# The opening of a macaron transformer block: order of the loads, identity multiplies on TensorE, and finer waits in the first feed-forward

**Profiler page.** The page is one execution under the profiler, slowest core; times in us unless marked ns, Lnnn a source line. Parts: engine busy times, 40 slices in busy tenths (PEclk is TensorE's granted clock), DMA queues, the critical chain, the costliest instruction groups (busy, mean ns, idle before and its releaser), DMA issues.

```text
span 420.9 us, 8244 instructions
## 1 busy us (share of the span) xinstructions
PE 402.2 (96%) x2865; PEld 307.0 (73%) x2865; DVE 300.5 (71%) x1010; ACT 296.3 (70%) x815; POOL 210.4 (50%) x298
## 2 busy tenths in 40 slices
PE   2899987999999999999999999999999999999995
PEld 1687865776777778777678876777777776779783
DVE  5786488888988856998885588788766998454211
ACT  2475686788888855887885588888765889724462
POOL 5262227675776634767564555666643865511000
PEclk9999998999999999999999999999999999999999
DMA  8971520001000000010000001000000000001511
GB/s 232 252 224 64 160 90 2 2 2 51 2 2 0 2 2 1 2 51 0 2 3 0 2 2 51 2 2 0 2 2 0 2 2 2 0 2 50 150 50 51
DMA packets 24084, 15.95 MB, mean 38 GB/s; under 512 B 7086, under 2 KB 20844, under 8 KB 24044
## 3 DMA queue, kind: packets, MB, share of 16 engines
q1 hardware_dynamic: 23334, 15.10, 13.1%
q10 hardware_dynamic: 710, 0.34, 0.3%
HBM read 12.29 MB, written 1.05 MB: 32 GB/s over the span
## 4 chain that ended last, share of the span: by engine, by line
PE 86%; DVE 7%; ACT 5%; DMA 1%; issue 0%; POOL 0%; DVEq 0%
PE bank L974 16%; PE bank L958 15%; PE bank L945 14%; PE bank L983 7%; PE bank L862 7%; PE bank L873 7%; PE bank L804 6%; PE bank L805 5%; PE bank L806 5%; ACT prob L506 3%; PE bank L811 3%; PE bank L848 2%; PE bank L906 2%; DVE prob L702 1%; DVE probT L718 1%; DMA x_res<-in_L_attn_resid_stream 1%
## 5 line engine op out<-in xcount | busy, mean ns | idle before, releaser
L391 POOL TENSOR_TENSOR prob<-prob,row_rec 128x128 f32<-128x128 f32 (+3 forms) x256 | 177.2, 724 | 132.8 <-DVE row_rec L709 132.6
L506 ACT ACTIVATE prob<-prob,neg_max 128x128 f32<-128x128 f32 (+3 forms) x256 | 140.2, 549 | 52.0 <-DVE neg_max L702 52.0
L702 DVE CUSTOM_DVE_ANT_0 prob<-bank,mask 128x128 f32<-128x128 f32 (+3 forms) x256 | 109.3, 483 | 13.5 <-PE bank L945 13.1
L958 PE MATMUL bank<-ident,prob 128*128 128x128 f32 x640 | 86.4, 275 | 2.5 <-DVE probT L718 2.1
L958 PEld LDWEIGHTS bank<-ident,prob 128*128 128x128 f32 x640 | 75.4, 141 | 16.0 <-DVE probT L718 2.7
L974 PE MATMUL bank<-probT,v_sb 128*64 128x256 f32 (+3 forms) x512 | 76.0, 439 | 0.0
L718 DVE COPY probT<-bank 128x512 f32<-128x512 f32 (+1 forms) x96 | 56.4, 595 | 24.2 <-PE bank L958 21.8
L974 PEld LDWEIGHTS bank<-probT,v_sb 128*64 128x64 f32 x512 | 33.9, 136 | 42.8 <-issue 38.2
L516 ACT COPY probT<-bank 128x512 f32<-128x512 f32 (+1 forms) x96 | 48.4, 511 | 16.4 <-PE bank L958 14.4
L506 ACT ACTIVATION_READ_ACCUMULATOR prob<-prob,neg_max 128x1 f32 x256 | 47.9, 187 | 0.0
L945 PE MATMUL bank<-k_hi,q_lo 64*128 64x128 f32 (+3 forms) x256 | 45.2, 347 | 0.6 <-DVE probT L718 0.4
(11 more groups left out here) (68 smaller groups left out, 555.4 us busy)
## 6 DMA issues: line engine op xcount, KB each, us to landing
w_sb<-in_L_ffn_w SPq DMA_DIRECT2D x32, 256.0 KB, 4.1
xcur_hi<-xT_hi SPq DMA_DIRECT2D x4, 256.0 KB, 2.3
xcur_lo<-xT_lo SPq DMA_DIRECT2D x4, 256.0 KB, 2.5
out_x<-x_res SPq DMA_DIRECT2D x4, 256.0 KB, 2.4
x_res<-in_L_attn_resid_stream SPq DMA_DIRECT2D x3, 256.0 KB, 4.5
probT<-in_L_attn_W_q SPq DMA_DIRECT2D x1, 512.0 KB, 7.6
probT<-in_L_attn_W_k SPq DMA_DIRECT2D x1, 512.0 KB, 9.2
probT<-in_L_attn_W_v SPq DMA_DIRECT2D x1, 512.0 KB, 8.2
```

The costliest lines, as they stand in the source:

```text
L391: pool.tensor_tensor(chunk, chunk, row_rec[:, p % 2, s:s + 1].broadcast_to([P, P * (qi + 1)]), ALU.mult).then_inc(prob_ready, 1)
L506: act.activation(chunk, chunk, ACT.Exp, bias=neg_max[:, p % 2, s:s + 1], scale=-1.0, accum_out=row_sum[:, p % 2, s:s + 1]).then_inc(exp_do ...
L702: dve.tensor_tensor_reduce(prob[:, p % 2, h, Q_AT[qi]:Q_AT[qi] + w], src, mask[:, S - w:S], -SCALE, BIG, ALU.add, ALU.min, neg_max[:, p % ...
L958: ins = pe.transpose(bank[:, at + (qi - key) * P:at + (qi - key + 1) * P], prob[:, p % 2, h, Q_AT[qi] + key * P:Q_AT[qi] + (key + 1) * P], ...
```

**Starting point.**

| | value |
|---|---|
| time, median of 3 runs | 423.59 us |
| time of the profiled execution | 422.74 us |
| its span | 420.9 us |
| PE busy | 402.2 us (96%) |
| DVE busy | 300.5 us (71%) |
| ACT busy | 296.3 us (70%) |
| POOL busy | 210.4 us (50%) |
| share of PE in the chain that ended last | 86% |
| PE in the first three of 40 slices, tenths | 2, 8, 9 |

**Computes.**

```python
x = x + 0.5 * ffn(layernorm(x))
x = x + attn(layernorm(x))                       # causal, 16 heads of 64
x = x + 0.5 * ffn(layernorm(x))

def ffn(x):                                      # normalizes its already normalized input again
    x_attn = layernorm(x, ln_g, ln_b) @ attn_w + attn_b + x
    g = x_attn.reshape(2, 8, 128, 128)           # 8 experts, 2 micro-batches of 128 rows each
    h = gelu(einsum('metd,edf->metf', g, w1) + b1)
    y = einsum('metf,efd->metd', h, w2) + b2
    return gelu(y @ next_w + next_b)
```

**Change tried.** TensorE multiplies the identity by itself, 8 times before the constants' transpose and 5 times behind it, into a bank that nothing reads then. The load of x2 goes behind x0 on SyncE's queue; six rows of constants are loaded through ScalarE's queue, four through SyncE's. A transpose waits for its own tile instead of for all four of its sequence. In the first front, the transposes of both sequences' once-normalized x stand ahead of the second multiply by `attn_w`. The front's adds cover columns 0 to 127 and then 128 to 511, instead of two halves of 256, and the wait for the second adds moves from a half's third expert to its second; these apply to all four fronts.

```diff
-        ROWS = ((C_LNG, ..), (C_LNB, ..), (C_ATTNB, ..), (C_B2, b2), (C_B1, ..),
-                (C_NEXTB, ..), (C_ALNW, ..), (C_ALNB, ..), (C_BQ, ..), (C_BK, ..))
+        ROWS = ((C_LNG, ..), (C_LNB, ..), (C_ATTNB, ..), (C_NEXTB, ..),
+                (C_ALNW, ..), (C_ALNB, ..), (C_B2, b2), (C_B1, ..), (C_BQ, ..), (C_BK, ..))
...
             load_x(0)
-            load_rows(sp, 0, 5)
+            load_x(2)
+            load_rows(sp, 6, 10)
...
-            act.dma_start(x_res[:, 2 * TB:3 * TB, :], x_dram[:, 2 * TB:3 * TB, :]).then_inc(x_in[2], 16)
-            load_rows(act, 5, 10)
+            load_rows(act, 0, 6)
...
             def front_add(f, k):
-                for half in range(2):
-                    cols = slice(half * 2 * P, half * 2 * P + 2 * P)
+                for cols in (slice(0, P), slice(P, S)):
...
-                if which == 0:
-                    pe.wait_ge(normed_once, TB * (once_before(n) + 1))
-                else:
-                    pe.wait_ge(normed_twice, TB * (n + 1))
-                transpose_tiles(bank[j], lambda t: src[:, b * TB + t, :]).then_inc(full, 1)
+                for t in range(TB):
+                    if which == 0:
+                        pe.wait_ge(normed_once, TB * once_before(n) + t + 1)
+                    else:
+                        pe.wait_ge(normed_twice, TB * n + t + 1)
+                    ins = pe.transpose(bank[j][:, t * P:(t + 1) * P], src[:, b * TB + t, :], ident[:])
+                ins.then_inc(full, 1)
...
                 attn_dense_one(0, 0, 0)
-                front_transpose(0, 0, 0, 0)
+                for j in range(2):
+                    front_transpose(0, 0, 0, j)
                 attn_dense_one(0, 0, 1)
-                front_transpose(0, 0, 0, 1)
...
-                if i == 2:
+                if i == 1:
                     pe.wait_ge(xattn_ready, 8 * f + 4 * k + 4)
...
+            def warm(count):
+                for _ in range(count):
+                    pe.matmul(banks[5][:, 0:P], ident[:], ident[:], start=True, stop=True)
+
             pe.wait_ge(ident_ready, 1)
+            warm(8)
             pe.wait_ge(rows_in, 16 * 10)
             pe.transpose(banks[7][:, 0:NCONST], const_rows[:], ident[0:NCONST, 0:NCONST]).then_inc(consts_T, 1)
+            warm(5)
             pe.wait_ge(consts_ready, 1)
             first_front()
```

More of the change, by code:

```diff
@@ L273, in macaron_kernel @@
         row = lambda v: v.rearrange("(a d) -> a d", d=P)
-        ROWS = ((C_LNG, row(ln_g)), (C_LNB, row(ln_b)), (C_ATTNB, row(attn_b)), (C_B2, b2),
+        ROWS = ((C_LNG, row(ln_g)), (C_LNB, row(ln_b)), (C_ATTNB, row(attn_b)), (C_NEXTB, row(next_b)),
+                (C_ALNW, row(aln_w)), (C_ALNB, row(aln_b)), (C_B2, b2),
                 (C_B1, b1.rearrange("e (c d) -> (e c) d", d=P)),
-                (C_NEXTB, row(next_b)), (C_ALNW, row(aln_w)), (C_ALNB, row(aln_b)),
                 (C_BQ, b_q.rearrange("(j t) e -> j (t e)", t=2)),
```

**After the run.** Run time stayed within half a per cent, down by 0.48%.

| | before | after |
|---|---|---|
| time, median of 8 runs | 423.27 us (420.91 to 423.85) | 420.56 us (419.58 to 422.24) |
| ratio, 95% interval | | 0.9952 (0.9929 to 0.9975) |
| time of the profiled execution | 422.74 us | 419.58 us |
| its span | 420.9 us | 417.8 us |

The kernel is faster by 2.0 us by the ratio (0.0048 of 423.27); the two medians lie 2.7 us apart.

A forecast was written before the change was run, and what follows sets the result against it. TensorE's nearly unbroken chain from the first hidden matmul bounds the opening, then ScalarE behind W_v. Of 2.7 us earlier start, 1.8 remain: 423.6 - 1.8 = 421.8 us, range 420.4 to 423.3 us.

The forecast's parts named there:

- The rate of the early matmuls: Opening, first multiply by attn_w: 1.88 us against 0.86 for the second; full rate through identity multiplies gains about 1 us.
- The waits for single tiles: Opening, first transposes: waiting tile by tile overlaps most of their 1.12 us with VectorE, about 1 us more on their branch.
- The sum: Whole kernel: 423.6 us less the 1.8 us of lead that remain gives 421.8 us.
- The start of the first hidden matmul: Opening: VectorE sets the pace, once-normalized tiles done at 11.82 us, first hidden matmul near 13.2 us, 2.7 us earlier.
- the loading of x0: Opening: loading x0 alone first may add some tenths of a us to the 2.7 us earlier start.
- The wait for W_v: First four experts: ScalarE may round only after W_v lands at 22.16 us; fourth output stage no earlier than 26.4 us.
- ScalarE, not TensorE, sets them: Fourth output stage: 1.8 us of the 2.7 us lead remain, an amount set by ScalarE rather than TensorE.
- The finer adds of the other fronts: Fronts after the first: the finer adds were counted as nothing; later stages follow TensorE and should keep the lead.

**Why the prediction was right, and where its terms were off.**

The main cause: with the change the first hidden matmul starts 3.36 us earlier (12.55 instead of 15.91 us), but ScalarE must round the attention projections between the first experts, and W_v lands at 21.8 us, hardly earlier than before. ScalarE's rounding and gelus from there on set the fourth output stage, and 1.86 us of the lead are left behind it. With the rounding moved one expert later the loss was gone: the lead was 3.20 us before and behind the four experts, and the kernel took 419.81 us. The two profiled executions lie 3.1 us apart because one of them also had a dip of TensorE's clock at about 70 us, worth 1.56 us. The medians mix executions with and without it, so the gain of 2.0 us by the ratio is not the opening's alone: among executions that have the dip it is 1.6 us, among those without it 0.9.

- The rate of the early matmuls. The forecast put about 1 us on the first multiply by `attn_w`, which ran at half the rate. Right: with the identity multiplies added alone it took 0.94 instead of 1.88 us, and the first hidden matmul came 1.71 us earlier, of which 0.23 us are an earlier x0 in that execution. The granted clock in the profile reads 1.00 throughout the opening before, so the slow stretch shows only in the durations of equal matmuls. What TensorE had done ahead of it is in the timeline: 0.33 us of work in the first 8.6 us before, and 3.79 us of identity multiplies from 2.04 us on after. The Trainium skill, "TensorE: Matmul & The Clock Gate", section "Part 1: The HAM clock gate (the "warmup" mystery)", says that the default state of the array is throttled to 1.2 GHz and that activity releases it; the durations agree.

- The waits for single tiles. The forecast gave them about 1 us more, out of the 1.12 us that four transposes took. That counts part of one gain twice, for the four transposes take 0.66 us once the multiplies of the identity run ahead of them. From VectorE's last twice-normalized tile to the first multiply by `attn_w` it was 1.01 us in the kernel before, 0.32 us with everything but the identity multiplies, 0.56 us with the identity multiplies alone, and 0.46 us with both. So these waits are worth 0.7 us at the slow rate and 0.1 us at the full one. The sum did not suffer, since the forecast let VectorE set the start of the first hidden matmul.

- The start of the first hidden matmul. The forecast said 13.2 us; it was 12.55. The term that failed is the loading of x0, allowed "some tenths" on top: with x2 behind it instead of beside it, x0's statistics began at 3.55 instead of 4.45 us, 0.9 us earlier, and VectorE's whole sequence moved with them. From VectorE's last once-normalized tile to the first hidden matmul it then took 1.62 us, where the forecast had 1.4, so the sum was less wrong than this term. In the three traces with the old order of loads the statistics began at 4.22 to 4.45 us, in the three with the new one at 3.35 to 3.71 us. The Trainium skill, "DMA: Bandwidth & Descriptors", section "Issuing engines are not separate DMA queues", says that transfers issued from different engines run on the same 16 DMA engines and interleave; that fits x0's landing 0.9 us earlier, though the order of loads was not run by itself.

- The wait for W_v. The forecast left its landing at 22.16 us and put the fourth output stage at 26.4 at the earliest. W_v was there at 21.80, and the stage started at 26.16. The step was right. That its lead of 1.8 us came out at 1.86 is in part luck: the stage started 0.24 us earlier than forecast, but behind its wait it is 1.97 us long in the chain, where the forecast had half of 3.45.

- "ScalarE, not TensorE, sets them." Right, shown from three sides. Without the identity multiplies the first hidden matmul was 1.08 us later and the fourth output stage 0.09. With the identity multiplies alone a lead of 1.71 us was kept to 1.60. In the kernel before, moving the rounding changed nothing (423.14 us, ratio 0.9985 to 1.0030), since TensorE came too late to wait for it.

- The finer adds of the other fronts, counted as nothing. They cost a little: the 16 hidden matmuls behind the second front took 3.63 us in all three kernels that have them and 3.49 us in the three that have not, and the lead went from 1.86 us at that front to 1.74 at 70 us. In the second feed-forward the transposes of its second front started at 393.53 us before and 390.24 after, and the last transposes at 416.77 and 413.61, so that lead went from 3.29 to 3.16 us. The finer adds and the earlier wait for them were not run apart from each other.

- The sum. The forecast was 421.8 us, the measured median 420.56. The trace has 1.74 us of lead at 70 us, near the 1.8 forecast. Behind that the profiled execution before lost another 1.56 us to a granted clock of 0.51 after an idle time of 2.12 us, and the one after did not. The forecast had no such term, and the median moved further than forecast because five of the eight executions after were without the dip; of the eight before, one time, 420.91 us, lies in the group without it. Compared at the same mean clock the change is worth 1.6 us with this dip (423.16 to 421.56, the latter only three executions) and 0.9 us without it (420.75 to 419.81). Why it is less without the dip stays open: no execution of the kernel before without the dip was traced. The two groups of the kernel before lie 2.4 us apart, 0.8 us more than the dip costs in the traces, so something else differs between them too. Whether the change makes the dip rarer (20 of 28 executions before, 3 of 8 after) stays open too; without the identity multiplies all of ten had it, with only the multiplies six of ten.

**What to carry to other kernels.**

An earlier start is worth only as much as the next transfer with a fixed landing time lets through: look behind the change for engine waits on a DMA, and add up that engine's work from the landing on. Two parts of a change did not add up here: with the identity multiplies alone the first hidden matmul led by 1.7 us, with everything but them by 2.3 us, and 1.6 and 1.8 us were left behind the wait; together they led by 3.4 us, and 1.9 us were left. Moving each rounding of 1 us, the work that hangs on the late load, behind the next expert won another 1.3 us at the same place. Look at the parts counted as nothing too: with the finer adds the next hidden matmuls took 0.14 us longer. When a change moves work in time, compare leads at several landmarks of the two traces, not only spans, as a clock dip elsewhere can double the difference: here the lead was 1.74 us ahead of it and 3.30 us behind.

**What was unexpected of the hardware.**

After 2.12 us without a matmul TensorE's granted clock fell to the 1.2 GHz level in some executions of the same kernel and not in others. In the profiled execution before, 512-column matmuls of the attention projections behind it came 0.43 us apart instead of 0.23 us:

```profile
72.36 0.43 PE bank L804
```

```profile
69.96 0.23 PE bank L803
```

The first fence is the chain before, the second the chain after, each behind the same six transposes. This one dip cost 1.56 us in the trace. By their mean clock the 28 executions of the kernel before fall into 420.6 to 421.0 us without it and 422.3 to 423.9 us with it, medians 2.4 us apart, so the dip alone does not account for the whole distance. The Trainium skill's page "TensorE: Matmul & The Clock Gate", section "Part 1: The HAM clock gate (the "warmup" mystery)", tells of the same kernel starting with a different number of slow matmuls from run to run. The opening of the kernel before agrees, where the second multiply by `attn_w` took 0.86 us in one execution and 1.39 us in another; for the dip in mid-kernel no run here shows what decides.
